# Second-weight jobs that begin with H11 in a Winograd-style feed-forward kernel

## The diff under test

The w2 and output-projection jobs do product 1 before product 2, and load a11 before a12. In a w1 job, whose H11 is final after the second product, the four units of H11 are worked during the fourth product, the others during the sixth, the seventh and the first of the w2 job. GpSimd's sums are four instructions of 128x512 each instead of one of 128x2048. The bias on x is added by ScalarE instead of GpSimd: before its first units of a feed-forward phase, and in attention after the first of the two pieces of a chunk.

```diff
-ORD = {1: (1, 2, 6, 7, 5, 4, 3), 2: (2, 1, 3, 7, 6, 4, 5)}
+ORD = {1: (1, 2, 6, 7, 5, 4, 3), 2: (1, 2, 3, 7, 6, 4, 5)}
...
-        first, second = ("a11", "a12") if kind(J) == 1 else ("a12", "a11")
-        row = {first: freed[0], second: freed[1], "a21": freed[2], "s3": freed[2],
+        row = {"a11": freed[0], "a12": freed[1], "a21": freed[2], "s3": freed[2],
...
+            if c % 2 == 0:
+                add_bias(ph, cs("bcp"))
...
+        UPOS = {3: 0, 5: 4, 6: 8}
...
-                    if k == 1 and pos >= 4:
-                        s = 4 * (pos - 4) + b
+                    if k == 1 and pos in UPOS:
+                        s = UPOS[pos] + b
                         fraction(J, s)
-                        if s > 0:
+                        if s not in (0, 4):
                             rotate(J, s - 1)
-                        if s == 11:
-                            rotate(J, 11)
+                    elif k == 1 and pos == 4 and b == 0:
+                        rotate(J, 3)
                     elif JOBS[J][0] == "w2" and pos == 0:
                         fraction(J - 1, 12 + b)
-                        if b > 0:
-                            rotate(J - 1, 11 + b)
+                        rotate(J - 1, 11 + b)
...
+        def add_bias(ph, col):
+
+            off, half = geo(ph)
+            x = xbuf(ph)
+            t.wait_ge(s_setup, SETUP_N)
+            t.wait_ge(s_xn, 4 * ph + 4)
+            for kk in range(8):
+                xk = x[:, kk, off:off + 2 * half]
+                ins = eng.activation(xk, xk, AF.Identity, bias=col[:, kk:kk + 1])
+            t.done(ins, s_xb)
...
-                    t.wait_ge(s_ev, 28 * J + 4 * (4 + qi))
+                    t.wait_ge(s_ev, 28 * J + (8, 20, 24, 28)[qi])
...
-                    units(J, 0, 12)
-                    units(J, 12, 16)
+                    if J in PH_FIRST:
+                        add_bias(JOBS[J][1], b2h)
+                    units(J, 0, 4)
+                    units(J, 4, 16)
...
+            def total(op, out, a, b):
+
+                for kt in range(4):
+                    o = slice(512 * kt, 512 * kt + 512)
+                    ins = op(sl[out][:, o], sl[a][:, o], sl[b][:, o])
+                g.done(ins, s_s)
+
...
-            g.done(eng.tensor_add(sl["s1"], sl["a21"], sl["a22"]), s_s)
+            total(eng.tensor_add, "s1", "a21", "a22")
...
-            for n, nm in enumerate((first, second, "a21", "a22")):
+            for n, nm in enumerate(("a11", "a12", "a21", "a22")):
```

More of the change, by code:

```diff
@@ L694, in dve_attention, with act_attention @@
                 v.done(eng.tensor_copy(ar(O_CARRY + 372, 1024), val_t(4)), s_carry)
-    def act_attention(t, eng, ph):
+    def act_attention(t, eng, ph, add_bias):
         for c in (2 * (ph // 3), 2 * (ph // 3) + 1):
@@ L1163, in act_prog @@
             if ph % 3 == 1:
-                act_attention(t, eng, ph)
+                act_attention(t, eng, ph, add_bias)
             for J in range(PH_FIRST[ph], PH_END[ph]):
                 if JOBS[J][0] == "w1":
-                    units(J, 0, 12)
-                    units(J, 12, 16)
+                    if J in PH_FIRST:
+                        add_bias(JOBS[J][1], b2h)
+                    units(J, 0, 4)
+                    units(J, 4, 16)
     def pool_prog(eng):
@@ L1185, in combos @@
             g.wait_ge(s_w["a22"], 16 * (J + 1))
-            g.done(eng.tensor_add(sl["s1"], sl["a21"], sl["a22"]), s_s)
+            total(eng.tensor_add, "s1", "a21", "a22")
             g.settle()
             g.wait_ge(s_w["a11"], 16 * (J + 1))
-            g.done(eng.tensor_sub(sl["s3"], sl["a11"], sl["a21"]), s_s)
+            total(eng.tensor_sub, "s3", "a11", "a21")
             slot_free(J, 5)
-            g.done(eng.tensor_sub(sl["s2"], sl["s1"], sl["a11"]), s_s)
+            total(eng.tensor_sub, "s2", "s1", "a11")
             g.settle()
@@ L1194, in combos @@
             g.wait_ge(s_w["a12"], 16 * (J + 1))
[L1195 to L1207, removed]
+            total(eng.tensor_sub, "s4", "a12", "s2")
         for ph in range(6):
             if ph % 3 == 1:
-                add_bias(ph)
                 pool_attention(g, eng, ph)
@@ L1214, in pool_prog @@
                 combos(J)
-                if J == PH_FIRST[ph] and ph % 3 != 1:
-                    add_bias(ph)
     def sp_prog(eng):
```

## The program it belongs to

```python
x = x + 0.5 * ffn(layernorm(x)); x = x + attn(layernorm(x)); x = x + 0.5 * ffn(layernorm(x))
# x: (2, 8192, 1024), f32
def ffn(x):                                   # W1: 1024 x 4096, W2: 4096 x 1024
    hidden = x @ W1 + b1
    imag = w_imag * sin(theta + hidden * 0.1)
    q = hidden + (cos(theta) * w_real + sin(theta) * w_imag) * imag * 0.1
    return relu(q) @ W2 + b2
def attn(x):                                  # 16 heads, windows of 32 tokens
    # disp = x @ w_disp, val = x @ w_val; for each of the 32 offsets two GELUs of 16 numbers a head
    # give a logit; softmax over the window, weighted sum of val
    return out @ w_cproj + b_cproj
```

## Baseline

| what | value |
|---|---|
| time, median of 2 runs | 5133.19 us (5037.29 to 5229.09) |
| profiled execution, its own time | 4893.67 us |
| its span, slowest core (others from 4844.6) | 4892.1 us |
| granted TensorE clock, mean of each core | 0.895 to 0.900 |
| busy: PE / DVE / ACT / POOL | 4401.6 / 2668.8 / 1206.3 / 808.7 us |
| chain that ended last | PE 75%, DVE 13%, ACT 5%, issue 5% |
| fraction (L1007), DVE, x256 | 1125 ns each |
| rotation (L1016), DVE, x256 | 1138 ns each |
| weight sums (L1186, L1189, L1191, L1195), POOL, 128x2048, x34 each | 4572 to 4707 ns each |
| one ScalarE activation of 128x1024 (L723) | 1147 ns |

### Profiler output for the unedited kernel

One profiled execution on the slowest core, in us unless ns is written; L12 is line 12 of the kernel. 1 busy time (PEld: TensorE's weight loads), 2 busy tenths in 40 slices (PEclk: granted clock), 3 DMA queues, 4 the chain that ended last, 5 costly groups with the idle time before them and its releaser, 6 DMA issues.

```text
span 4892.1 us, 50301 instructions; the slowest of 8 cores (4844.6 to 4892.1 us)
## 1 busy us (share of the span) xinstructions
PE 4401.6 (90%) x19490; PEld 3429.4 (70%) x19490; DVE 2668.8 (55%) x2862; ACT 1206.3 (25%) x1631; POOL 808.7 (17%) x210
## 2 busy tenths in 40 slices
PE   6999999978889988989878989889788898989898
PEld 5787877733338877878767878778242577878787
DVE  5555555464444655555565555555737265555654
ACT  1302122144440212030313031221536203030211
POOL 4111211010002311111131112110100222111210
PEclk8999999988779998999988999999869699999999
DMA  3111111003132111111121111110131311111110
GB/s 103 35 44 35 35 35 35 16 26 115 51 126 73 35 35 35 44 43 44 43 86 35 52 35 35 35 35 11 41 134 55 136 35 35 47 40 43 35 35 35
DMA packets 106073, 244.87 MB, mean 50 GB/s; under 512 B 4592, under 2 KB 16880, under 8 KB 103792
## 3 DMA queue, kind: packets, MB, share of 16 engines
q1 hardware_dynamic: 103472, 220.69, 13.8%
q0 software_dynamic: 2368, 20.97, 1.1%
HBM read 212.28 MB, written 29.36 MB: 49 GB/s over the span
## 4 chain that ended last, share of the span: by engine, by line
PE 75%; DVE 13%; ACT 5%; issue 5%; DMA 1%; DVEq 0%; ACTq 0%; SPq 0%; POOLq 0%
PE ps L863 59%; PE ps L460 5%; DVE arena L1016 4%; PE ps L446 2%; ACT arena L1134 2%; ACT arena L1137 2%; PE ps L490 2%; PE ps L511 2%; DVE arena L1007 1%; PE ps L410 1%; PE ps L495 1%; PE ps L817 1%; PE ps L514 1%; DVE bufq L904 1%; DVE bufq L990 1%
## 5 line engine op out<-in xcount | busy, mean ns | idle before, releaser
L863 PE MATMUL ps<-arena 128*128 128x256 f32 (+1 forms) x12160 | 2792.9, 394 | 221.0 <-ACT arena L1150 212.3
L863 PEld LDWEIGHTS ps<-arena 128*128 128x128 f32 x12160 | 2391.4, 197 | 619.4 <-issue 232.1
L1134 ACT ACTIVATE arena<-arena,thp 128x512 f32<-128x512 f32 (+1 forms) x256 | 185.7, 725 | 2434.6 <-DVE arena L966 1987.7
L1186 POOL TENSOR_TENSOR arena<-arena 128x2048 f32<-128x2048 f32 x34 | 157.0, 4618 | 2358.5 <-PE ps L863 2100.7
L863 PE MATMUL ps<-bufq,arena 128*128 128x272 f32 (+1 forms) x1536 | 369.7, 405 | 34.1 <-DVE arena L962 33.7
L1007 DVE SCALAR_TENSOR_TENSOR arena<-arena 128x512 f32<-128x512 f32 (+1 forms) x256 | 287.9, 1125 | 196.1 <-ACT arena L1137 196.1
L863 PE MATMUL ps<-bufp,arena 128*128 128x256 f32 x1536 | 354.4, 395 | 32.5 <-DVE bufp L912 16.6
L863 PEld LDWEIGHTS ps<-bufq,arena 128*128 128x128 f32 x1536 | 307.9, 201 | 92.8 <-issue 35.3
L863 PEld LDWEIGHTS ps<-bufp,arena 128*128 128x128 f32 x1536 | 304.7, 199 | 79.4 <-issue 33.9
L1016 DVE SCALAR_TENSOR_TENSOR arena<-arena,coef 128x512 f32<-128x512 f32 (+1 forms) x256 | 291.3, 1138 | 8.4 <-ACT arena L1142 8.4
L1195 POOL TENSOR_TENSOR arena<-arena 128x2048 f32<-128x2048 f32 x34 | 155.4, 4572 | 292.4 <-PE ps L863 291.5
(11 more groups left out here) (173 smaller groups left out, 3575.9 us busy)
## 6 DMA issues: line engine op xcount, KB each, us to landing
arena<-w SPq DMA_DIRECT2D x128, 1024.0 KB, 5.3
arena<-wval SPq DMA_DIRECT2D x64, 512.0 KB, 3.3
scratch<-arena POOLq DMA_DIRECT2D x16, 1280.0 KB, 5.1
arena<-scratch SPq DMA_DIRECT2D x32, 640.0 KB, 4.2
arena<-wcp SPq DMA_DIRECT2D x8, 1024.0 KB, 11.9
bufp<-xT SPq DMA_DIRECT2D x4, 1088.0 KB, 15.3
arena<-wdisp SPq DMA_DIRECT2D x4, 1024.0 KB, 7.6
bufq<-xT SPq DMA_DIRECT2D x4, 1024.0 KB, 9.6
```

Of the source, the lines that this page charges most:

```text
L863: ins = eng.matmul(bank(2 * b + m, q), wt[:, kt, mo:mo + 128], mv, start=(kt == 0), stop=(kt == 3))
L1134: t.done(eng.activation(atmp(0, g, n), h, AF.Identity, bias=thp[:, col:col + 1], scale=0.1 * INV2PI), s_uk)
L1186: g.done(eng.tensor_add(sl["s1"], sl["a21"], sl["a22"]), s_s)
```

## On the chip

Faster: a run takes 4.7% less time than it did.

| | before | after |
|---|---|---|
| time, median | 4978.07 us (10 runs) | 4693.56 us (11 runs) |
| ratio, 95% interval | | 0.953 (0.9503 to 0.9556) |
| span of the profiled execution | 4892.1 us | 4667.0 us |
| granted TensorE clock, mean of each core | 0.895 to 0.900 | 0.906 to 0.914 |
| DVE fraction, mean | 1125 ns | 860 ns |

The kernel is 4.7% faster. The 5133.19 us ahead of the prediction was the median of two of these ten runs. The ratio compares only executions in which neither die ran long at a lower clock, which is why it is not the quotient of the two medians; on the second chip of the experiments there was no such execution of any kernel, so its times stand without a ratio.

The account below looks back on a forecast made before the run. TensorE was taken to bound the kernel in the two feed-forward layers. 134 us over 16 pairs, less 10 for biases, gave 124 of 4892 (2.5%), 130 on 5133 us: 5000 us, 4810 to 5100 eight times in ten.

Parts of the forecast that it names:

- where the wait was and that it would go: Start of second-weight jobs: H11's product first, H21's units asked for under 13 to 14 us of cover; nearly all 212.3 us goes.
- the pieces keep VectorE's lag inside the cover: VectorE's fraction step, 4.53 us beside a whole GpSimd sum, not 0.73: pieces let it in sooner, remaining lag stays covered.
- Without the pause I expect the later clock to hold throughout, about 0.925: 207.0 us.: Pair of feed-forward jobs, 896 matmuls: 207.0 us, not 191.5 at clock 1.00; gain 8.4 us a pair, 134 over 16, not 212.
- 10 us for the biases on ScalarE: Two attention stages: ScalarE adds the bias between chunks, at most 9 us each and 18 in all; 10 us charged.
- the start at 5133 us: Measured time of the kernel before, from which the forecast took 130 us (2.5%) to reach 5000 us.

## Review

### Why the prediction was right in its direction and wrong in its size

**The main cause.** The kernel became 4.7% faster (ratio 0.953, 0.9503 to 0.9556) because TensorE no longer waits at the start of the sixteen second-weight jobs. Before, it waited there for ScalarE's relu on twelve of the sixteen units of H, 212.3 us in all on core 2; after, no such wait is in the trace. Core 2 ended 236.6 us earlier (4892.1 to 4655.5 us). The pauses are 212.3 us of that, and 32.1 us are the second-weight jobs, which no longer restart from a pause; the first-weight jobs took 9.2 us more. With only the wait put back into the changed kernel (the first product asks again for twelve units) the ratio was 0.9859: the pause returned with 11.6 us, 184.9 us in 16 jobs, and TensorE restarted at half clock. On the chip of that run the changed kernel without that wait, and with no cut at zero where H has its relu, took 4537.35 us against its 4739.08, with both kinds of job at 1.00.

**Right: where the wait was and that it would go.** The prediction said that the first product, H11's, needs only units done two products earlier, and that H21's product would be covered by the one ahead. The new order alone, with whole sums and biases on GpSimd, gave 0.9563 (0.9518 to 0.9608).

**Right: the pieces keep VectorE's lag inside the cover.** With the order alone a wait of 2.0 us was left in each job before the second product (31.5 us in 16), and the fraction step took 1372 ns; with the pieces and the biases on ScalarE as well there was no such wait, and it took 860 ns (1125 in the kernel before). A sum as a whole grew from 4.6 to 6.1 us (four times 1534 ns). With the pieces alone, in the old order, 8.0 us of the pause stayed. The Trainium skill's page "SBUF — State Buffer", section "Who interferes with whom", states that a VectorE instruction with two inputs in SBUF contends with a GpSimd instruction that reads SBUF; the trace of the kernel before agrees, with the fraction taking 4.53 us beside a 4.52 us sum and 0.73 us without one.

**Wrong, the step that failed: "Without the pause I expect the later clock to hold throughout, about 0.925: 207.0 us."** The prediction saw a clock of 1.00 behind a pause and 0.93 at the end of the next first-weight job and read it as something the pause pays for. So it handed back 5.5 of the 13.9 us that a pair gained, 88 us over 16 pairs. But the pause always stood ahead of a second-weight job and never ahead of a first-weight job, so the rows could not tell time since a pause from kind of job. After the change, with no pause, the difference stayed: one pair has the first-weight job at 0.92 (104.7 us) and the second-weight job at 1.00 (96.6 us). Summed over the sixteen pairs, the first-weight jobs took 1750.2 us before and 1759.4 after on core 2, and 1762.3 and 1763.5 as the mean of eight cores. That is what was handed back, 1 to 9 us and not 88, and the second-weight jobs became shorter, not longer.

**What sets the two jobs' clocks apart is the data.** Second-weight jobs read H behind its relu, which sets every negative value to zero; first-weight jobs read the layer norm's output, which is not cut. What share of H is zero was not measured, and the runs on data were made on two chips of which neither is sure to be that of the main comparison. On a chip that holds the clock down, with the relu left out both jobs stood at 0.89 and 0.88 (108.2 and 109.3 us). On the same chip, with the layer norm's output cut at zero and the relu in place, they stood at 0.97 and 1.00 (99.4 and 96.7 us), in the same places of the program with no pause anywhere. On another chip, with both jobs' data uncut, both ran at 1.00 (96.7 and 96.5 us). So how far the clock is held down differs from chip to chip, and it differs within one execution too: cores 4 to 7 of the chip that holds it down stood at 0.87 to 0.89 without the relu and at 0.94 to 0.96 with both cuts. The Trainium skill's page "TensorE: Matmul & The Clock Gate", Part 1, section "Seeing it yourself", describes a limiter that lowers the clock while several cores of a die run dense matmuls and says to "benchmark and ablate with random data, because zeroed inputs run unthrottled". The two runs on the chip that holds the clock down point the same way, with 0.88 without the relu and 1.00 with it. The chip with 1.00 on uncut data on all eight cores does not agree with it, and for this case that measurement decides.

**What the pause did cost besides itself.** The prediction left the restart out. Its row of 1.00 begins 26 us behind a restart; in the first 5 us behind a 13.9 us pause the kernel before had 16 matmuls and a clock of 0.68. With the wait put back, behind an 11.6 us pause, the granted clock was 0.50, the 1.2 GHz level, and 12 matmuls were issued in 5 us where at 1.00 (2.4 GHz) it is 23; that second-weight job took 99.4 us where one without a pause takes 96.5 on that chip, 2.9 us more. The Trainium skill's page "TensorE: Matmul & The Clock Gate", Part 1, section "What's actually happening", has the half rate as the state of an idle TensorE; the 0.50 behind the pause agrees. In the main comparison the second-weight jobs of core 2 became 2.0 us shorter each.

**Wrong, small: 10 us for the biases on ScalarE.** The attention phase took 617.3 us before and 616.8 after. The projection's order changed in the same phase, so the biases were not measured alone.

**The interval.** The forecast of 5000 us, with 4810 to 5100, lies 306 us above the measured 4693.56. The clock handed back and the biases make 98 us of that: the gain was put at 124 us of 4892, 2.5%, and the profiled spans differ by 225.1 us, 4.6%. Most of the rest is the start at 5133 us, two runs whose ten-run median is 4978; the profiled execution of the kernel before took 4893.67. From there the same sum would have said 4770 us, and with the failed terms at nothing 4672.

**Open:** what the biases are worth alone, why the first-weight jobs with the cut reached 0.97 only, and why second-weight jobs stood at 0.98 on some cores and at 1.00 on others.

### What to carry to other kernels

Order the products of a job so that the first asks for the part of its input that was finished longest ago, and move that part's elementwise work ahead of the last products of the job before. Before a changing clock is tied to pauses, ask what else changes in the same place: compare stages that read different data, and look for the same stage without a pause. Add up all stages of a kind on one core, since a single pair can mislead. Count a pause of TensorE of about 10 us with its restart at half clock, here 2.9 us on 11.6.

### What the runs showed of the hardware

- The granted clock under full load on eight cores depended on the values multiplied: 0.88 or 0.89 with data not cut at zero, 0.97 to 1.00 with both jobs' data cut at zero, the same products on core 0 of the same chip (0.87 to 0.89 and 0.94 to 0.96 on its cores 4 to 7).
- Chips differ: products of uncut data ran at 1.00 on one chip and at 0.88 on another.
- A clock of 0.50 was granted in the 5 us behind a pause of 11.6 us on one chip, 0.68 behind one of 13.9 us in the main comparison, and 1.00 for the rest of the job.
- Cutting a GpSimd sum of 128x2048 (4.6 us) into four of 128x512 made it longer, 6.1 us. With the cut alone the VectorE fraction step beside it took 821 ns on average, not 1125 (the two in separate comparisons).
